# Rounding and low parts of a streamed adjacency matrix, in pairs of pieces

### What is the reference?

```python
h = relu(layernorm(x)); x = x + (adj.T @ h) / adj.sum(axis=0)[:, None]
h = relu(layernorm(x)); x = x + relu((S1 @ h) @ W1)          # S1 = D^-1/2 (adj + I) D^-1/2
h = relu(layernorm(x)); x = x + relu(S2 @ (h @ W2.T + b2))   # S2 alike, its own degree rule
u = relu(layernorm(x))
for _ in range(3):
    v = mlp_uv(adj @ u)      # three layers of 128 x 128 with bias and leaky relu
    u = mlp_vu(adj @ v)
x = x + v
```

### What does the change do?

ScalarE and VectorE take two neighbouring pieces (`k` and `k + 1`, `k` even) in one operation of 2 x 1024 columns, in pass 0 of 2 x 384 on VectorE. `hi` and `lo` hold six pieces instead of four, `ring` ten instead of seven, and semaphores count pairs. TensorE multiplies the `hi` of both pieces before the `lo` of both. `KEPT` is the last two pieces of a group instead of four spread ones. In pass 0 the column sums of the pair are kept apart, so the sums take two products for each block instead of one. The kept pieces are loaded at other places. The core of the diff:

```diff
@@ -20,11 +20,11 @@
 HALVES = KT // TH
 
 
-KEPT = (7, 15, 23, 31)
+KEPT = (30, 31)
 STREAMED = tuple(k for k in range(KT) if k not in KEPT)
-RING = 7
-HI = 4
-LO = 4
+RING = 10
+HI = 6
+LO = 6
 
 
 H0_AT = SC * len(KEPT) - 5
@@ -140,8 +140,9 @@
 
         def piece_sum(s):
 
-            to = cols[:, 1, 0:SPLIT, :] if s == SC - 1 else h_next[:, KT // 2 + (s - 1) * TH:KT // 2 + (s - 1) * TH + SPLIT, :]
-            return to.rearrange("p q f -> p (q f)")
+            if s == SC - 1:
+                return rows[:, :, 0:SPLIT, :].rearrange("p a q f -> p a (q f)")
+            return h_next[:, s * 2 * TH:s * 2 * TH + 2 * SPLIT, :].rearrange("p (a q) f -> p a (q f)", a=2)
 
         x_landed = sems("x_landed", HALVES)
         w_landed = sem("w_landed")
@@ -261,11 +262,15 @@
 
             return G - MLP0 * SC
 
-        def piece_source(k, s, G):
+        def pair_source(k, s):
 
             if k in KEPT:
-                return kept[:, bass.ds(s * len(KEPT) + KEPT.index(k), 1), :].rearrange("p a n -> p (a n)")
-            return ring[:, ring_slot(k), :]
+                return kept[:, s * len(KEPT):(s + 1) * len(KEPT), :]
+            return ring[:, ring_slot(k):ring_slot(k) + 2, :]
+
+        def pairs(G, k):
+
+            return ((G - SC) * KT + k) // 2 + 1
 
         def ring_slot(k):
 
@@ -273,7 +278,8 @@
 
         def ring_count(G, k):
 
-            return (G - SC) * (len(STREAMED) // RING) + (FIRST + STREAMED.index(k)) // RING + 1
+            at = FIRST + (G - SC) * len(STREAMED) + STREAMED.index(k)
+            return at // RING + 1
 
         def diagonal(s):
 
@@ -311,27 +317,28 @@
                         eng.wait_ge(row_summed, n - RING + 1)
                     eng.dma_start(ring[:, n % RING, :], adj[k * P:(k + 1) * P, s * WIDE:(s + 1) * WIDE])\
                        .then_inc(ring_landed[n % RING], 16)
-                    if s == 0 and k in KEPT:
-                        load_kept(KEPT.index(k))
+                    if n in (2 * RING, 3 * RING):
+                        load_kept(n // RING - 2)
 
             def superchunk(G, p, s, steps):
                 if p == 0:
                     first_pass(s)
                     return
                 for k in range(KT):
-                    if p == 1 and (s * KT + k) % 9 == 4 and len(KEPT) + (s * KT + k) // 9 < SC * len(KEPT):
+                    at = len(KEPT) + (s * KT + k) // 14
+                    if p == 1 and (s * KT + k) % 14 == 11 and at < SC * len(KEPT):
                         eng.wait_ge(pieces_used, FIRST)
-                        load_kept(len(KEPT) + (s * KT + k) // 9)
+                        load_kept(at)
                     if k in KEPT:
                         continue
                     m = STREAMED.index(k)
                     if m >= RING:
-                        eng.wait_ge(lo_ready, (G - SC) * PER + STREAMED[m - RING] + 1)
+                        eng.wait_ge(lo_ready, pairs(G, STREAMED[m - RING]))
                     elif p == 1 and s == 0:
                         eng.wait_ge(pieces_used, FIRST - RING + m + 1)
                         eng.wait_ge(row_summed, FIRST - RING + m + 1)
                     else:
-                        eng.wait_ge(lo_ready, (G - SC - 1) * PER + STREAMED[len(STREAMED) + m - RING] + 1)
+                        eng.wait_ge(lo_ready, pairs(G - 1, STREAMED[len(STREAMED) + m - RING]))
                     eng.dma_start(ring[:, ring_slot(k), :], adj_t[k * P:(k + 1) * P, bass.ds(s * WIDE, WIDE)])\
                        .then_inc(ring_landed[ring_slot(k)], 16)
 
@@ -400,21 +407,24 @@
                         eng.wait_ge(pieces_used, n - HI + 1)
                     elif n >= HI:
                         eng.wait_ge(row_summed, n - HI + 1)
-                    eng.activation(hi[:, k % HI, :], ring[:, n % RING, :], ACT.Copy,
+                    eng.activation(hi[:, n % HI, :], ring[:, n % RING, :], ACT.Copy,
                                    accum_out=row_part[:, k, s:s + 1]).then_inc(row_summed, 1)
 
                 def bulk(k):
+                    if k % 2:
+                        return
                     n = G * PER + k
-                    if p in (1, 2) and k in diagonal(s):
-
-                        eng.wait_ge(diag_added, diagonal_count(p, k))
-                    elif k not in KEPT:
-                        eng.wait_ge(ring_landed[ring_slot(k)], 16 * ring_count(G, k))
-                    elif p == 1:
-                        eng.wait_ge(kept_landed[s * len(KEPT) + KEPT.index(k)], 16)
-
-                    eng.wait_ge(pieces_used, n - HI + 1)
-                    eng.activation(hi[:, k % HI, :], piece_source(k, s, G), ACT.Copy).then_inc(hi_ready, 1)
+                    for part in (k, k + 1):
+                        if p in (1, 2) and part in diagonal(s):
+
+                            eng.wait_ge(diag_added, diagonal_count(p, part))
+                        elif part not in KEPT:
+                            eng.wait_ge(ring_landed[ring_slot(part)], 16 * ring_count(G, part))
+                        elif p == 1:
+                            eng.wait_ge(kept_landed[s * len(KEPT) + KEPT.index(part)], 16)
+
+                    eng.wait_ge(pieces_used, n - HI + 2)
+                    eng.activation(hi[:, n % HI:n % HI + 2, :], pair_source(k, s), ACT.Copy).then_inc(hi_ready, 1)
                 run(sum_rows if p == 0 else bulk, steps)
 
             def copy_split(h, G, s):
@@ -633,25 +643,30 @@
 
             def superchunk(G, p, s, steps):
                 def add_and_split(k):
+                    if k % 2:
+                        return
                     n = G * PER + k
-                    piece = ring[:, n % RING, 0:SPLIT_COLS]
-                    eng.wait_ge(row_summed, n + 1)
+                    pair = ring[:, n % RING:n % RING + 2, 0:SPLIT_COLS]
+                    eng.wait_ge(row_summed, n + 2)
                     if k == 0:
-                        eng.tensor_scalar(piece_sum(s), piece, 1.0, None, ALU.mult).then_inc(piece_added, 1)
+                        eng.tensor_scalar(piece_sum(s), pair, 1.0, None, ALU.mult).then_inc(piece_added, 1)
                     else:
-                        eng.wait_ge(piece_added, n - KT)
-                        eng.tensor_tensor(piece_sum(s), piece_sum(s), piece, ALU.add).then_inc(piece_added, 1)
+                        eng.wait_ge(piece_added, (n - KT) // 2)
+                        eng.tensor_tensor(piece_sum(s), piece_sum(s), pair, ALU.add).then_inc(piece_added, 1)
                     if n >= KT + LO:
-                        eng.wait_ge(pieces_used, n - LO + 1)
-                    eng.tensor_tensor(lo[:, k % LO, 0:SPLIT_COLS], piece, hi[:, k % HI, 0:SPLIT_COLS].bitcast(F32),
+                        eng.wait_ge(pieces_used, n - LO + 2)
+                    eng.tensor_tensor(lo[:, n % LO:n % LO + 2, 0:SPLIT_COLS], pair,
+                                      hi[:, n % HI:n % HI + 2, 0:SPLIT_COLS].bitcast(F32),
                                       ALU.subtract).then_inc(sub_ready, 1)
 
                 def bulk(k):
+                    if k % 2:
+                        return
                     n = G * PER + k
-                    eng.wait_ge(hi_ready, n - FIRST + 1)
-                    eng.wait_ge(pieces_used, n - LO + 1)
-                    eng.tensor_tensor(lo[:, k % LO, :], piece_source(k, s, G), hi[:, k % HI, :].bitcast(F32),
-                                      ALU.subtract).then_inc(lo_ready, 1)
+                    eng.wait_ge(hi_ready, pairs(G, k))
+                    eng.wait_ge(pieces_used, n - LO + 2)
+                    eng.tensor_tensor(lo[:, n % LO:n % LO + 2, :], pair_source(k, s),
+                                      hi[:, n % HI:n % HI + 2, :].bitcast(F32), ALU.subtract).then_inc(lo_ready, 1)
                 run(bulk if p > 0 else add_and_split if s > 0 else None, steps)
 
             def invert_col_sums(h, G, s):
@@ -896,28 +911,36 @@
 
                         for h in range(2):
                             eng.wait_ge(x_updated[h], s - 1)
+                    first, last = k == 0, k == KT - 1
                     eng.wait_ge(ring_landed[n % RING], 16 * (n // RING + 1))
-                    first, last = k == 0, k == KT - 1
                     for j in range(SPLIT if s > 0 else 0, 2 * TH):
                         op = eng.matmul(nodes(s, j), ring[:, n % RING, j * P:(j + 1) * P], h0[:, k, :],
                                         start=first and (j % 2 == 0 or s > 0 and j == SPLIT), stop=last,
                                         skip_group_check=True)
-                    if s > 0:
-                        if first and s == 1:
-                            eng.wait_ge(h_ready, HALVES)
-                        eng.wait_ge(row_summed, n + 1)
-                        eng.matmul(split_acc(s), b[:, k, :], hi[:, k % HI, 0:SPLIT_COLS], start=first, stop=False,
-                                   skip_group_check=True)
```

(70 more changed lines are left out.)

### Where does the old version spend its time?

The page is one execution under the profiler, slowest core; times in us unless marked ns, Lnnn a source line. Parts: engine busy times, 40 slices in busy tenths (PEclk is TensorE's granted clock), DMA queues, the critical chain, the costliest instruction groups (busy, mean ns, idle before and its releaser), DMA issues.

```text
span 1587.0 us, 22832 instructions
## 1 busy us (share of the span) xinstructions
PE 1569.3 (99%) x8007; PEld 1337.8 (84%) x8007; DVE 1363.3 (86%) x1785; ACT 1287.3 (81%) x1616; POOL 132.9 (8%) x117
## 2 busy tenths in 40 slices
PE   7999999999999999999999999999999999999998
PEld 7999987888788887888888888888888888888886
DVE  5477789999999999988998889888898888988986
ACT  7776777788787887888888888888788888888885
POOL 2200130130402303000000000000000000000000
PEclk9999999999999999999999999999999999999999
DMA  9999999999899998988998889998889898989995
GB/s 363 339 324 311 314 320 339 353 342 338 276 312 303 313 309 303 316 304 304 310 314 300 301 300 314 311 312 303 301 295 322 307 308 303 303 299 316 329 324 168
DMA packets 142676, 492.85 MB, mean 311 GB/s; under 512 B 15440, under 2 KB 23632, under 8 KB 142560
## 3 DMA queue, kind: packets, MB, share of 16 engines
q1 hardware_dynamic: 134160, 486.86, 88.9%
q10 hardware_dynamic: 7920, 3.93, 0.8%
q0 software_dynamic: 480, 0.59, 0.1%
HBM read 489.23 MB, written 2.10 MB: 310 GB/s over the span
## 4 chain that ended last, share of the span: by engine, by line
PE 81%; DVE 2%; issue 1%; POOL 0%; DMA 0%; ACT 0%; DVEq 0%
PE ps L946 25%; PE ps L933 25%; PE ps L936 25%; PE ps L1031 2%; DVE lo L653 1%; PE ps L1012 1%; PE ps L1014 1%; PE ps L1013 1%; POOL ring L863 0%; PE ps L996 0%; PE ps L975 0%; PE ps L989 0%; PE ps L982 0%; DVE rows L580 0%; DMA ring<-in_adj_t 0%
## 5 line engine op out<-in xcount | busy, mean ns | idle before, releaser
L653 DVE TENSOR_TENSOR lo<-ring,hi 128x1024 fp32r<-128x1024 f32 x784 | 949.0, 1226 | 122.2 <-ACT hi L417 83.0
L417 ACT ACTIVATE hi<-ring 128x1024 fp32r<-128x1024 f32 x784 | 824.1, 1060 | 205.8 <-PE ps L946 179.4
L933 PE MATMUL ps<-hi,h_lo 128*128 128x512 f32 x1792 | 560.6, 394 | 2.5 <-ACT hi L417 2.5
L946 PE MATMUL ps<-lo,h_hi 128*128 128x512 f32 x1792 | 554.7, 391 | 1.3 <-DVE lo L653 0.7
L936 PE MATMUL ps<-hi,h_hi 128*128 128x512 f32 x1792 | 553.4, 390 | 0.0
L946 PEld LDWEIGHTS ps<-lo,h_hi 128*128 128x128 f32 x1792 | 334.8, 188 | 76.4 <-DVE lo L653 7.5
L936 PEld LDWEIGHTS ps<-hi,h_hi 128*128 128x128 f32 x1792 | 336.7, 188 | 71.0
L933 PEld LDWEIGHTS ps<-hi,h_lo 128*128 128x128 f32 x1792 | 330.3, 188 | 66.1 <-issue 2.8
L902 PE MATMUL ps<-kept,ring 128*128 128x129 f32 x1472 | 181.1, 276 | 8.8 <-ACT kept L362 8.8
L902 PEld LDWEIGHTS ps<-kept,ring 128*128 128x128 f32 x1472 | 178.6, 193 | 8.7 <-issue 8.7
L403 ACT ACTIVATE hi<-ring 128x1024 fp32r<-128x1024 f32 x128 | 135.0, 1055 | 54.3 <-DMA ring<-in_adj 35.8
(11 more groups left out here) (99 smaller groups left out, 752.8 us busy)
## 6 DMA issues: line engine op xcount, KB each, us to landing
ring<-in_adj_t SPq DMA_DIRECT2D x784, 512.0 KB, 5.0
ring<-in_adj SPq DMA_DIRECT2D x128, 512.0 KB, 5.1
kept<-in_adj_t SPq DMA_DIRECT2D x16, 512.0 KB, 6.4
out<-xs ACTq DMA_DIRECT2D x8, 256.0 KB, 5.0
xs<-in_x ACTq DMA_DIRECT2D x7, 256.0 KB, 8.3
xs<-in_x SPq DMA_DIRECT2D x1, 256.0 KB, 3.4
mw<-in_L_gnn_uv_W POOLq DMA_DIRECT2D x3, 64.0 KB, 5.7
h_next<-in_L_gnn_vu_W POOLq DMA_DIRECT2D x2, 64.0 KB, 5.8
```

Source lines behind the costliest of these rows:

```text
L417: eng.activation(hi[:, k % HI, :], piece_source(k, s, G), ACT.Copy).then_inc(hi_ready, 1)
L653: eng.tensor_tensor(lo[:, k % LO, :], piece_source(k, s, G), hi[:, k % HI, :].bitcast(F32), ALU.subtract).then_inc(lo_ready, 1)
L933: eng.matmul(acc(s % 2, h), b[:, k, :], hi[:, k % HI, h * BANK:(h + 1) * BANK], start=first, stop=False)
L946: op = eng.matmul(acc(s % 2, h), a[:, k, :], lo[:, k % LO, h * BANK:(h + 1) * BANK], start=False, stop=last)
```

### How fast was the old version?

| what | value |
|---|---|
| median of three runs | 1589.09 us (1588.25 to 1591.4) |
| profiled execution, time / span | 1588.79 us / 1587.0 us |
| TensorE matmuls busy | 1569.3 us (99%) |
| VectorE busy | 1363.3 us (86%) |
| ScalarE busy | 1287.3 us (81%) |
| GpSimd busy | 132.9 us (8%) |
| moved by DMA | 492.85 MB, mean 311 GB/s |

### What happened to the run time?

Change in run time: +0.72%.

The changed kernel takes 1600.97 us (median, 1600.72 to 1601.72), against 1589.13 us before: a ratio of 1.0072, with a 95% interval of 1.0059 to 1.0085. It is slower by 0.7%, 12 us.

The account below looks back on a forecast made before the run. The prediction took TensorE to bound the kernel where the change acts. Eight fewer identity products (-2.0 us) and nine more column-sum products (+2.2) gave +0.2 us, with two or three of doubt: 1589.5 us, range 1584 to 1598.

Parts of the forecast that it names:

- TensorE sets the end where the change acts, and one piece takes 1.36 us: From 720 to 1060 us: TensorE busy for all 340.00 us, a piece's six matmuls following one another without a gap.
- Two pairs of lead (5.44 us) cover rounding and subtraction (2.12 + 2.45 us), so there is no steady wait: Handing pairs to TensorE: rounding may start when three pairs are left, so 5.44 us cover 2.12 + 2.45 us.
- The saved fixed costs of VectorE and ScalarE lie off the path: Rounding and subtraction: a pair takes at most 2.45 and 2.12 us against TensorE's 2.72; savings don't move the end.
- Small terms on TensorE, +0.2 us, and the one wait for rounding: TensorE: fewer identity products save 2.0 us, more column-sum products add 2.2; the 2.5 us wait may shrink or grow about equally.
- The transfers fit, 329 GB/s: DMA streams 30 pieces of 32 instead of 28: 307 GB/s become about 329, against 355 delivered in the first 60 us.
- The strongest other side, slow transfers with 1603 us: Last stages: transfers at, say, 325 GB/s make a group 48.4 us instead of about 47.9, ending near 1603; slower had chance 0.25.

### Why was the prediction wrong?

The kernel became 12 us slower (1589.13 to 1600.97 us); forecast was no change, 1589.5 us with a range of 1584 to 1598.

**The main cause.** Of the loss, 10.9 us lie in the stretch from pass 1 to the first group of pass 3 (440.35 us before, 451.25 after), where the steps of layer normalization run between the pieces; the rest, in pass 0, isn't told apart from the spread between executions. VectorE's small steps kept their places, counted in pieces, but the subtractions around them became nearly twice as long (1226 to 2294 ns) and half as many. Three things follow, and a run was made for each:

- Small steps that stood on two sides of a subtraction now stand together ahead of a pair, so that a pair of low parts came as much as 4.26 us after the one before it, where TensorE takes 2.72 us for a pair. Moving only the sums of the statistics ahead by one pair took 6.8 us off the stretch, with the wait for GpSimd unchanged at 10.0 us. This is the largest part.
- In 11 places a single pair lay between the variance and the normalization. GpSimd's power (variance to inverse deviation), started right behind the start of that pair's subtraction, took 3.02 us, and VectorE waited 10.0 us for it in all. With that wait alone taken away (rows scaled by a constant) the stretch fell by 4.2 us.
- GpSimd's adds of the identity to the later pieces of a pass's second group stand behind that power in its order, and ScalarE's rounding waited for them, up to 6.0 us at once (3.6 before). With these adds ahead of the power the stretch fell by 3.7 us.

The three add up to 14.7 us, more than the 10.9 us lost, so the three aren't independent or the change also won something in this stretch; which, no run separates. With sums and variance both moved to the update of `x`, one pair earlier, which relieves all three, the stretch took 438.13 us and the kernel 1588.69 us, the time of the kernel before (ratio 0.9996, 0.9987 to 1.0006), with every pair left as it was. The same move in the kernel of single pieces cost 4.3 us in the stretch (1594.5 us in all): the old places suited single pieces, not pairs.

**Step by step.**

- *TensorE sets the end where the change acts, and one piece takes 1.36 us.* Right for passes 3 to 7: 910.45 us from the end of the first group of pass 3 in both kernels. The step was read from 720 to 1060 us and taken for the whole kernel. In passes 1 and 2 TensorE was nearly always busy too, but VectorE, the third busy time of the row, had less to spare: before, it was busy for 315.55 of the 340 us from 380 to 720 us, against 299.40 us in the stretch that was read.

```profile
380.00:720.00 340.00, 338.98 (x1606) 280.40 (x1605) 315.55 (x417) 277.56 (x348) 64.00 (x47) 1.00 0.89 305
```

- *Two pairs of lead (5.44 us) cover rounding and subtraction (2.12 + 2.45 us), so there is no steady wait.* This step failed. It counted one long operation of each engine and put at nothing, without a reason, what stands between the long operations on the same engine: statistics, variance and bias, 0.86 + 0.38 + 0.17 + 0.68 = 2.09 us ahead of one subtraction, and up to 0.9 us of waiting for GpSimd ahead of another. By its own sum 5.44 - 2.12 - 2.45 = 0.87 us was to spare. TensorE's waits for low parts rose from 0.7 us in 3 waits to 5.5 us in 17, in the list of waits alone.
- *The saved fixed costs of VectorE and ScalarE lie off the path.* Right: 61 and 82 us of busy time less, and no time won from them in passes 3 to 7.
- *Small terms on TensorE, +0.2 us, and the one wait for rounding.* They stayed small: that wait, at the first piece of pass 1, was 2.5 us before and 2.0 us after, though three shorter ones joined it (3.4 us in all).
- *The transfers fit, 329 GB/s.* Right to the figure, at a share of 0.91.
- *The strongest other side, slow transfers with 1603 us.* Its time is near what was measured, but by luck: its mechanism did not happen, as groups of passes 3 to 7 take as long as before, 48.05 us (it had put them at 47.9).

GpSimd's slower power could have been foreseen. In the kernel before, its durations in that stretch were already of two kinds: 1.01 to 1.02 us twice, where no subtraction had just begun, and 1.92 to 2.00 us elsewhere, just behind the start of a subtraction of 1024 columns. One of each:

```profile
292.10 1.96 POOL L821 TENSOR_TENSOR rstd<-var_eps,minus_half 128x4 f32<-128x4 f32 x1 [2.23 <-DVE var_eps L574]
305.15 1.02 POOL L821 TENSOR_TENSOR rstd<-var_eps,minus_half 128x4 f32<-128x4 f32 x1 [9.68 <-DVE var_eps L574]
```

The Trainium skill, page "SBUF — State Buffer", section "Who interferes with whom", says that a VectorE operation with two inputs in SBUF contends with a GpSimd operation that reads SBUF, and that the later one is held up for the whole instruction. For GpSimd the traces agree: behind 2048 columns the power took 3.02 us, and with the subtraction in halves 1.95 us again. For VectorE they don't: three subtractions of the kernel after began 0.43 us behind the start of a power and took their usual 2.28 us. One of them:

```profile
359.38 1.02 POOL L836 TENSOR_TENSOR rstd<-var_eps,minus_half 128x4 f32<-128x4 f32 x1 [0.81 <-DVE var_eps L584]
359.81 2.28 DVE L668 TENSOR_TENSOR lo<-ring,hi 128x2048 fp32r<-128x2048 f32 x1
```

### What carries over to other kernels?

When operations that pace a pipeline are merged, put the small steps between them in new places: count, on each engine, everything that now stands between two of the long operations, and compare it with what the bound engine takes for one unit and with the lead that the buffers give. Do that for the stage with the least room, not for the one with the cleanest trace. A freed share of busy time says nothing here: VectorE went from 86% to 81% busy while TensorE waited for it more.

### What did the runs show of the hardware?

An operation of GpSimd on 128 x 4 elements took 1.02 us where no VectorE subtraction had just begun, 1.95 us behind the start of one of 1024 columns and 3.02 us behind one of 2048: each time about 1 us more for every 1024 columns. The other way round less was seen: a subtraction of 2048 columns that began behind such an operation took its usual 2.28 us, one that began behind the start of a GpSimd add up to 2.55 us. Its adds of 128 x 128, 0.45 us alone, reached 1.46 us before, outside a few far longer ones, and 2.59 us after. Four of these adds took 6.2 to 6.5 us before, and one 7.93 us after; VectorE ran one subtraction after another beside them, but what held them up wasn't tried.
